# A two-layer network on one core: the last row tile's stages move beside the next batch's first heads

**Profiler page.** One profiled execution on the slowest core, in us unless ns is written; L12 is line 12 of the kernel. 1 busy time (PEld: TensorE's weight loads), 2 busy tenths in 40 slices (PEclk: granted clock), 3 DMA queues, 4 the chain that ended last, 5 costly groups with the idle time before them and its releaser, 6 DMA issues. The chain is left out here.

```text
span 4643.6 us, 71401 instructions
## 1 busy us (share of the span) xinstructions
PE 3729.9 (80%) x22928; PEld 3052.8 (66%) x22928; DVE 3300.6 (71%) x8998; ACT 2440.0 (53%) x5233; POOL 1527.2 (33%) x3759
## 2 busy tenths in 40 slices
PE   2388999898548888999845888889974688889997
PEld 1267777777436777777733777777863477777785
DVE  5977888882387788888148778888715877788851
ACT  1266666762136666666214666666521556666642
POOL 1354333420134443332014444432201444434210
PEclk8567777767657777777666777767766677776777
DMA  3000000000000000000000000000000000000000
GB/s 102 1 1 4 4 4 2 2 1 3 8 1 1 4 4 3 2 2 2 2 8 1 4 4 1 3 2 2 2 2 8 1 4 4 4 1 3 2 2 3
DMA packets 23924, 24.97 MB, mean 5 GB/s; under 512 B 6278, under 2 KB 22679, under 8 KB 23450
## 3 DMA queue, kind: packets, MB, share of 16 engines
q1 hardware_dynamic: 13198, 12.11, 0.9%
q10 hardware_dynamic: 10252, 7.38, 0.5%
HBM read 15.30 MB, written 4.19 MB: 4 GB/s over the span
## 5 line engine op out<-in xcount | busy, mean ns | idle before, releaser
L867 ACT ACTIVATE signs<-scores,limit 128x256 bf16<-128x256 f32 (+6 forms) x896 | 743.3, 830 | 267.5 <-POOL limit L1021 116.6
L673 PEld LDWEIGHTS ps_o<-v,probs 128*128 128x128 f32 x4608 | 760.8, 251 | 173.6 <-ACT probs L875 103.4
L673 PE MATMUL ps_o<-v,probs 128*128 128x17 f32 x4608 | 792.7, 311 | 98.7 <-ACT probs L875 73.5
L875 ACT ACTIVATE probs<-ring 128x512 f32<-128x512 f32 (+3 forms) x768 | 373.2, 486 | 800.0 <-PE ring L652 763.6
L1201 DVE MAX8 tops<-rest 128x8 f32<-128x256 f32 (+6 forms) x896 | 741.9, 828 | 31.2
L1021 POOL TENSOR_SCALAR limit<-sums,step_size,limit 128x1 f32<-128x1 f32 x448 | 206.8, 462 | 1227.5 <-ACT signs L867 1227.5
L651 PE MATMUL ring<-qT,kT 128*128 128x128 bf16 x2304 | 424.4, 264 | 110.4 <-issue 107.0
L652 PE MATMUL ring<-identb,drop 128*128 128x128 bf16 x2304 | 428.0, 266 | 0.0
L867 ACT ACTIVATE signs<-scores,first_limit 128x256 bf16<-128x256 f32 (+6 forms) x448 | 371.1, 828 | 105.6 <-DVE scores L1150 56.1
L622 PE MATMUL sring<-kT,qT 96*128 96x512 bf16 (+3 forms) x768 | 265.7, 407 | 193.2 <-DVE scores L1150 189.7
L1150 DVE TENSOR_SCALAR_CACHE_REDUCE scores<-sring 128x512 f32<-128x512 f32 (+3 forms) x768 | 400.6, 545 | 10.1 <-PE sring L625 4.9
(11 more groups left out here) (194 smaller groups left out, 7316.3 us busy)
## 6 DMA issues: line engine op xcount, KB each, us to landing
w<-in_W ACTq DMA_DIRECT2D x2, 2048.0 KB, 11.1
X<-in_x SPq DMA_DIRECT2D x32, 128.0 KB, 2.1
out<-X SPq DMA_DIRECT2D x32, 128.0 KB, 1.7
down_rows<-in_W_con ACTq DMA_DIRECT2D x1, 1024.0 KB, 6.0
up_rows<-in_W_expT SPq DMA_DIRECT2D x1, 1024.0 KB, 11.5
w_qkv<-in_WqkvT SPq DMA_DIRECT2D x1, 768.0 KB
down_tree<-in_down_tree ACTq DMA_DIRECT2D x1, 512.0 KB
up_tree<-in_up_tree SPq DMA_DIRECT2D x1, 512.0 KB
```

The lines of the kernel that those rows point to most:

```text
L673: last = nc.tensor.matmul(ps_o[:, h, :], probs[:, pv[0] % NP, j * P:(j + 1) * P], k["v0"][:, kt, h, :], start=(kt == 0), stop=(kt == t))
L867: nc.scalar.activation(signs[:, 0:width], scores[:, n % NS, 0:width], ACT.Sign, bias=at, scale=-1.0, accum_out=sums[:, n % NR, j:j + 1]).t ...
L875: nc.scalar.activation(probs[:, ex[0] % NP, 0:cw], ps[:, 0:cw], ACT.Exp, scale=1.0 / SCALE)\
```

**Starting point.**

- time, median of 3 runs: 4650.68 us
- time of the profiled execution: 4645.2 us
- its span, first to last instruction: 4643.6 us
- TensorE busy: 3729.9 us (80%)
- VectorE busy: 3300.6 us (71%)
- ScalarE busy: 2440.0 us (53%)
- GpSimd busy: 1527.2 us (33%)
- mean granted TensorE clock: 0.711

**Reference program.**

```python
x = x + L0_attn(layernorm(x), Wq, Wk, Wv, Wo)
x = x + L0_ffn(layernorm(x), W_exp, up_weights, down_weights, W_con, ...)
x = x + L1_attn(layernorm(x), Wqkv, bqkv, Wout, bout, gamma, beta)
x = x + L1_ffn(layernorm(x), Wg, bg, W1, b1, W2, b2)
```

**Patch.** One function, `batch_blocks`, now writes the slots three times: a first program (batch 0), a looped program (batches 1 to 3) and a last program. `part(b, own, older)` says whether a program has heads of its own batch (`own`) and stages left over from the batch before (`older`).

- A program with heads has slots -14 to 132 (`BEGIN` to `WRAP`): it ends with the last `values`, and the stages q of its first tile stand in slots -14 to -9.
- What stood in slots 133 to 159 stands 144 slots earlier in the next program (`LEAD` = -11): slots -11 to 15. So r = 0 to 26 of the older tile 7 stand in slots -11 to 15, and r = 16 to 26 of the older tile 6 in slots -11 to -1. In `stages_at` these tiles are t = -1 and t = -2.
- The last program has only those 27 slots.
- The older tiles' rows stay in X over the barrier, so X has four tiles: 8 tiles of a batch fill it twice. At a start SyncE loads two tiles only (four in the first program); tile t + 4 is loaded when tile t is stored.
- The copy of r = 16 to `y1` for tile 6 is made at the end of a program (`take_mixed`), since PSUM items are counted anew in each.
- Waits that count runs of a stage add the older ones (`runs_before`).

The core of the diff (indentation left aside):

```diff
-XR = 5
+XR = 4
-SLOTS = (T - 1) * H + FIRST + NSTAGE
+WRAP = (T - 1) * H + FIRST
+LEAD = WRAP - (T + 1) * H
+BEGIN = -H + min(QSLOTS)
+PASSED = H
+
+def slots(own, older):
+    return range(BEGIN if own else LEAD, WRAP if own else LEAD + NSTAGE)
+
+def stages_at(n, own, older):
+    found = []
+    for r in range(NSTAGE - 1, -1, -1):
+        t, rest = divmod(n - FIRST - r, H)
+        if rest == 0 and own and 0 <= t < T:
+            found.append((r, t))
+        elif rest == 0 and older and n >= LEAD and -2 <= t + 1 < 0:
+            found.append((r, t + 1))
+    return found
...
-            for t in range(XR):
+                    first = -2 if older else 0
+                    done = T - 2 if own else 0
+                    for t in range(XR + first if own else 0):
                         load(t)
-            for t in range(T):
+                    for u, t in enumerate(range(first, done)):
...
-            for q in range(QSTAGES):
-                q_middle(q, 0)
-                q_last(q, 0)
-            for n in range(-S_AHEAD, SLOTS):
+                    for n in slots(own, older):
...
                 elif r == 16:
-                    nc.vector.tensor_copy(y1[:, :], dfull()[:, 0:D]).then_inc(s["drained"], 1)
-                    dve.wait_ge(s["drained"], ditems[0])
+                            if t + runs_before(r) > 0 or not older:
+                                take_mixed()
                     measure(y1[:, :])
...
+                    if own:
+                        take_mixed()
+
+        def between_parts():
+            nc.sync.sem_clear(clear)
+            nc.all_engine_barrier()
+
+        part(0, True, False)
+        between_parts()
+        with nc.Fori(1, B) as b:
+            part(b, True, True)
+            between_parts()
+        part(B, False, True)
```

More of the change, by code:

```diff
@@ L68, with qstages_at @@
 HEADS = T * H
-SLOTS = (T - 1) * H + FIRST + NSTAGE
[L72 to L80, removed]
+WRAP = (T - 1) * H + FIRST
[13 more added lines that the diff above has]
+    return found
+def qstages_at(n, own):
+    q, t = QSLOTS.get(n % H), n // H + 1
+    return [(q, t)] if own and q is not None and 0 <= t < T and (q, t) != (QSTAGES - 1, 0) else []
 def rope_tables():
@@ L406, in chunks, with ring_marks, batch_blocks @@
     return [(c, min(CH, width - c)) for c in range(0, width, CH)]
[L409 removed]
+def ring_marks(own, older):
     middle, last = {3: 2, 6: 1, 21: 2, 24: 2}, {0: 1, 2: 1, 5: 1, 9: 2, 14: 1, 18: 1, 20: 1}
     q_middle, q_last = {2: 1}, {0: 1, 3: 4}
[L414 to L416 removed]
+    count, marks = 0, {}
+    for n in slots(own, older):
+        if own and n % G == 0 and 0 <= n - G < HEADS:
             count += 1
             marks["max", n // G - 1] = count
[L419 removed]
+        if own and 0 <= n - LAG < HEADS:
             count += len(chunks(n - LAG))
             marks["turned", n - LAG] = count
[L422 to L423 removed]
+        count += sum(middle.get(r, 0) + last.get(r, 0) for r, _ in stages_at(n, own, older))
+        count += sum(q_middle.get(q, 0) + q_last.get(q, 0) for q, _ in qstages_at(n, own))
     return marks
[L427 removed]
+def batch_blocks(nc, x_in, x_out, k, sems, experts_in):
     with ExitStack() as ctx:
@@ L495, in batch_block @@
         s = sems
+        numbers = [x.num for x in s["x_loaded"] + s["out_stored"]] + [x.num for x in s.values() if not isinstance(x, list)]
+        clear = range(min(numbers), max(numbers) + 1)
         ident, identb = k["ident"], k["identb"]
-        marks = ring_marks()
         def copied_upto(n):
@@ L506, in counts_in @@
                     if head is not None and H <= head < HEADS]
-        count_order = [c for n in range(-S_AHEAD, SLOTS) for half in range(2) for c in counts_in(n, half)]
+        count_order = [c for n in range(-S_AHEAD, HEADS) for half in range(2) for c in counts_in(n, half)]
         def counted_upto(n, j):
             return count_order.index((n, j)) + 1
[L514 to L519, removed]
-            for t in range(XR):
-                load(t)
-            for t in range(T):
[L524 to L530, removed]
@@ L1359, in program @@
             sems[name] = ctx.enter_context(nc.semaphore(name))
-        numbers = [x.num for x in sems["x_loaded"] + sems["out_stored"]] + [sems[name].num for name in names]
         x_rows = w["x"].rearrange("b n d -> (b n) d")
         out_rows = out.rearrange("b n d -> (b n) d")
-        with nc.Fori(0, B) as b:
-            batch_block(nc, b, x_rows, out_rows, k, sems, experts_in)
-            nc.sync.sem_clear(range(min(numbers), max(numbers) + 1))
-            nc.all_engine_barrier()
+        batch_blocks(nc, x_rows, out_rows, k, sems, experts_in)
 def kernel(**inputs):
```

1378 lines of the change are left out of this document (696 added, 682 removed).

**Predicted.** Latency was taken to bound the stages and VectorE tile 0's heads. Three passages each save 48.6 us, 145.8, less 4.6: 141.2 off 4645.2 gives 4504, plus 5.5 to the median: 4509 us, range 4445 to 4570.

**After the run.** Run time went down by 3.8%.

The changed kernel takes 4472.79 us (median of four runs, 4470.76 to 4475.78) against 4650.24 for the kernel before on the same chip: a ratio of 0.9624, 95% interval 0.9612 to 0.9636. The forecast was 4509 with 4445 to 4570 as its range; faster, as the likeliest case had it, but by 177 us where it said 142. The profiled spans are 4473.0 and 4643.6 us, 170.6 apart.

A forecast was written before the change was run, and what follows sets the result against it.

The forecast's parts named there:

- likeliest case: Whole kernel: the prediction's own sum, 4509 us, faster by 141.2 us; chance 0.61.
- Bound and mechanism: Passage between batches: latency limits the stages, VectorE tile 0's heads; overlapping them cuts 235.5 us to 186.9.
- Barrier: From the end of the copy of y1 to X's issue: 1.5 us (1.0 to 3.0).
- Lead: From X's issue to the first search of a batch: 74.6 us, between 66.2 and 80.5.
- Heads of tile 0: First search to sixteenth drop: 110.8 us, from 92.5 alone, 6.3 of VectorE's work and 12 of waits.
- lower bound: Added waits among tile 0's heads: from nothing up to 28.8 us, with 12 us taken.
- All hidden: Rival: split, q = 3 and waits for r = 24 and r = 26 vanish behind other work; 4447 us, chance 0.16.
- X with four tiles: Store and load of an X tile: 3.9 us within three slots, 22 us, so it costs nothing.
- Last program: Start of the last program: one more barrier (1.5 us) and a fresh branch (3.1 us), 4.6 us added.
- Clock: TensorE in the moved stages: the sum keeps their durations at granted clocks 0.82 and 0.66.
- Half clock: Rival: TensorE runs the stages at the thin stretches' clock; a passage saves 21.4 us, total 4591 us; chance 0.17.
- The clock pays it back: Rival: later tiles get a lower TensorE clock; 6.7 us each eats the gain, 4702 us at 0.70; chance 0.04.

The follow-up runs named there:

- short_before: The kernel before with four instead of seven rounds of the search in tile 0's searches: 4537.28 us, ratio 0.9741.
- apart: The changed kernel with the last tiles' stages 16 slots earlier, beside the stages q and not beside tile 0's heads: 4603.54 us, ratio 0.9906 to the kernel before.
- short_after: The changed kernel with four instead of seven rounds of the search in tile 0's searches: 4393.91 us, ratio 0.9439 to the kernel before.
- ring4: The kernel before with X of four tiles instead of five and nothing else: 4644.54 us, ratio 0.9998.
- heads_pe9: The changed kernel with the turned scores of each of tile 0's heads computed nine times over on TensorE: 4470.59 us, ratio 0.9609 to the kernel before.
- scale_first: The changed kernel with GpSimd's scale of r = 16 of tile 6 ahead of the split of q and k: 4466.44 us, ratio 0.9613 to the kernel before.
- deep: The changed kernel with the last tiles' stages 16 slots later, beside tile 0's and tile 1's heads: 4428.63 us, ratio 0.9533 to the kernel before.
- hold: scale_first with GpSimd's work on y1 held back until VectorE's copies into the stack are done: 4470.24 us, ratio 0.9605 to the kernel before.

**Why the prediction was right, and which terms missed.**

**Bound and mechanism.** Right. Latency bounded the stages and VectorE tile 0's heads; where the two are laid over each other, they take VectorE's 90.91 us of work and 11 us of idle time. `short_before` shows that VectorE bounds the heads, `apart` shows how much each cover gives.

**Barrier.** 1.42 to 1.54 us against 1.5.

**Lead.** 74.6 forecast; 73.65 and 73.4 in two passages. Step by step, behind X's issue: the rotation done at 12.0 (12.6), the split at 17.3 (17.9), r = 1 at 20.1 (20.1), the transposes of r = 18 at 27.4 (28.1), and 46.3 us from there to the end of r = 11 (46.5). TensorE's timeline, after:

```profile
2211.28 2.08 PE L592 MATMUL dring<-w_o,oT 128*128 128x256 f32 x4 [6.01 <-ACT oT L846]
2213.15 2.80 PE L618 MATMUL ring<-identb,stack 128*128 128x128 bf16 x32
...
2218.56 1.17 PE L577 MATMUL ring<-ident,xn 128*128 128x128 f32 x4 [2.22 <-ACT xn L856]
```

The first passage has 69.8 us: X was there 1 us earlier, and TensorE's granted clock was 0.83, against 0.79. By it r = 3's product with `m_up` took 5.16 us in place of 5.89 and the sixteen matmuls of r = 25 3.72 in place of 5.41.

**Heads of tile 0.** This is the step that failed: 110.8 us forecast, 101.9 to 102.3 measured. Own work of VectorE: 6.3 forecast, and it is busy for 90.91 - 83.25 = 7.66 us more, 1.6 of them by slow copies (last section), so 6.1. Waits: 12 forecast; its idle time grew from 9.15 to 10.99, by 1.8. The prediction took the 21.0 us from r = 20 to r = 24, added four heads' 7 us of TensorE and 2.6 us of table loads, 30.6 in all, and set this against four slots. The chain in the merged stretch is 23.94 us, and 23.41 in `short_after`, where nothing else sets the pace. TensorE's timeline shows why, here of the changed kernel:

```profile
2336.89 1.22 PE L774 MATMUL ring<-xgT,w 128*128 128x128 f32 x4
2338.04 0.28 PE L775 MATMUL ring<-unsentT,identb 8*128 8x128 bf16 x1
2338.25 0.61 PE L698 MATMUL ps_o<-v,probs 128*128 128x17 f32 x2
...
2341.14 0.61 PE L698 MATMUL ps_o<-v,probs 128*128 128x17 f32 x2 [1.24 <-ACT probs L897]
...
2342.22 1.22 PE L783 MATMUL dring<-b,sentT 8*128 8x256 f32 x2
2343.36 5.92 PE L785 MATMUL dring<-w,scratch 128*128 128x256 f32 x16
```

and the same place before:

```profile
2340.38 0.28 PE L750 MATMUL ring<-unsentT,identb 8*128 8x128 bf16 x1
2341.89 1.22 PE L758 MATMUL dring<-b,sentT 8*128 8x256 f32 x2 [1.23 <-ACT scratch L887]
```

The experts of r = 21 stand in the queue as one block that no head's work enters. Between its end and r = 23 stand two heads, not four, and they fill a gap of 1.23 us that was there already, the wait for ScalarE's GELU: 2340.66 to 2341.89 before, 2338.32 to 2342.22 now, 2.7 us more. ScalarE's timeline has the loads:

```profile
2328.00 1.28 ACT L909 ACT_TABLE_LOAD   x1
...
2339.52 1.28 ACT L897 ACT_TABLE_LOAD   x1
```

The first runs while TensorE is in the block, the second inside the 3.9 us. So the error was to add, for each slot of a chain, all that other work does on its engines; what adds is what stands in one queue between two steps of the chain, less the wait that was there. r = 24 to r = 26 is the same: 11.65 us, not 17.3. The prediction's lower bound, no waits at all, was much nearer than its own value. So half of its rival *All hidden* came true, the waits at r = 24 and r = 26; the other half did not, as the lead took 73.65 us and not 66.2.

**X with four tiles.** Right: free, by `ring4`, and SyncE's own wait for a store ahead of a load is 30.7 us in 22 times, at most 1.8.

**Last program.** 4.6 forecast, of which 3.1 for a fresh branch; 1.07 us measured between the copy of `y1` and r = 16. The 3 us are paid where the loop goes round (4.49 of `issue` in `apart`), and the last program is not entered by that branch. In the changed kernel they lie beside X's transfer, which takes 3.1 us there and 2.1 in the first passage, so at most 1 us of them shows.

**Clock.** *Half clock* did not cost what it might have: the lead had 0.79 and the heads 0.64 (before: the earlier trace rows). The experts of r = 21 ran at 1.22 us for four matmuls in both kernels, which the sum had taken over with its 21.0. The Trainium skill's "TensorE: Matmul & The Clock Gate", "Part 1: The HAM clock gate", has it that activity releases the throttle. `heads_pe9` agrees with that, 0.73 against 0.64 with more work in the same stretch; the last values of a batch do not, 0.50 with TensorE busy for 30.18 of 32 us. *The clock pays it back* was told as 6.7 us for each tile; it is at most 1 to 3 us for a batch, 6.4 in all, and `scale_first`, with the same slots, has 0.9 in all (865.5, 864.9 and 864.8 us); so no run ties these few us to the change.

**What to carry to other kernels.**

Where one stretch waits and the next one works, lay the first over the second. What the covered chain then costs is the work that it adds to the engine that sets the cover's pace (7.66 us here) and little more (1.8), until the slots between two of its steps are together shorter than the chain between them; from there on the chain shows, as in `short_after` and in `deep`'s tile 1. Don't add another stream's work to a chain slot by slot: read from the queue what stands between two of its steps, and subtract the wait that is there. And when a holder is taken away, name the next one before counting the gain: r = 1 moved by 5 us here, and the transposes behind it did not.

**What the runs showed of the hardware.**

**GpSimd blocks VectorE's copies.** The twelve bf16 copies into the stack take 1.72 us alone and 3.31 beside GpSimd's three operations on `y1` of 0.72 us each:

```profile
2304.23 0.73 POOL L1070 TENSOR_TENSOR y<-xn,gamma 128x256 f32<-128x256 f32 x1 [0.72 <-ACT xn L856]
2305.03 0.72 POOL L1071 TENSOR_TENSOR y<-y,beta 128x256 f32<-128x256 f32 x1
2305.83 0.72 POOL L1072 TENSOR_TENSOR X<-X,y 128x256 f32<-128x256 f32 x1
```

```profile
2303.60 3.31 DVE L1138 COPY stack<-scratch 128x256 bf16<-128x256 bf16 x12
```

One copy takes 0.21 us, but three of the twelve take 0.75 to 0.76 there: each loses some 0.54, 1.6 in all, and with `hold` that is gone. MAX8 and the replacement beside the same operations in `hold` keep their 0.29 and 0.28. That fits the Trainium skill's page "SBUF — State Buffer", section "SBUF: two separate sides": the two engines share a pair of ports, and of GpSimd's operation and one of VectorE's that needs the pair, the one that starts first has it for its whole instruction. The three slow copies here take about as long as one operation of GpSimd, 0.72 us.

**The same tiles, another clock.** Tiles 1 to 7 have the same instructions in every kernel with their stages in place, and VectorE is busy for 703 us in them, yet they took 864.6 us in the kernel before with TensorE granted 0.74, 865.5, 867.4 and 867.7 in the changed one with 0.73, 0.71 and 0.72, and 871.5 in `short_before` with 0.71:

```profile
2482.90:3347.50 864.60, 761.18 (x4859) 627.62 (x4859) 702.86 (x1741) 554.87 (x1178) 340.39 (x839) 0.74 0.01 3
```

```profile
1280.50:2148.20 867.70, 776.78 (x4857) 639.09 (x4858) 703.06 (x1741) 556.37 (x1183) 342.58 (x843) 0.72 0.01 3
```

```profile
1278.00:2149.50 871.50, 780.87 (x4853) 642.40 (x4853) 703.87 (x1742) 555.56 (x1181) 342.26 (x842) 0.71 0.01 3
```

A few us for a batch is what this stretch differs by without an edit in it, from batch to batch of one execution too (865.5 to 867.8 us in the changed kernel); differences of that size between two kernels, as between `scale_first` and the changed one, are no verdict on the edit.
